# The K stage of an attention and expert layer: transposes before the block's products, their copy before the next exp, and a head pair's sums in four parts

## The edit

The transposes of block `j - 2` are recorded before the products of block `j`, and the exp of block `j` after the copy of those transposes and after the V products, which move from block `j - 3` to `j - 2`. The sums of a head pair become four parts (`least`, `weights`, `most`, `last`), one recorded in each loop pass, after the exp. `k_exp` is the last three lines of the old `k_proj`. The arithmetic is the same.

```diff
+
+            def k_exp(j):
+                bk = j % 3
                 ex_tok[j] = act(eT[j % 3][:], bank[bk], AF.Exp, nb_tok[j], kv_tr.get(j - 3),
                                 bias=nb[:, j:j + 1], acc=zs[:, j:j + 1])
                 btok[bk] = ex_tok[j]
...
+            k_sum = []
+
             def k_final(ch, bk, p):
                 q = slice(NB * ch, NB * ch + NB)
-                (all sums of the pair, recorded here at once)
+                tok = {}
+
+                def least():
+                    a = DV.run(lambda e: e.tensor_reduce(mn[:, ch:ch + 1], nm[:, q], AX.X,
+                                                         ALU.min), kf_tok.get(ch - 1))
+                    tok["s"] = act(sbs[:, q], nm[:, q], AF.Exp, a, bias=mn[:, ch:ch + 1],
+                                   scale=-1.0)
+
+                def weights():
+                    a = tt(DV, zw[:], sbs[:, q], zs[:, q], ALU.mult, tok["s"])
+                    a = DV.run(lambda e: e.reduce_sum(zt[:], zw[:], axis=AX.X), a)
+                    a = DV.run(lambda e: e.reciprocal(rz[:], zt[:]), a)
+                    a = ts(DV, sr[:], sbs[:, q], rz[:, 0:1], ALU.mult, None, None, a)
+                    tok["a"] = ts(DV, kacc[:], bank[bk][:, 0:128], sr[:, 0:1], ALU.mult, None, None,
+                                  a, p)
+
+                def add(b):
+                    tok["a"] = stt(DV, kacc[:], bank[bk][:, 128 * b:128 * (b + 1)], sr[:, b:b + 1],
+                                   kacc[:], ALU.mult, ALU.add, tok["a"])
+
+                def most():
+                    add(1)
+                    add(2)
+
+                def last():
+                    add(3)
+                    btok[bk] = tok["a"]
+                    for h in range(2):
...
+                k_sum.extend([least, weights, most, last])
 
-            for j in range(NJ + 3):
+            for j in range(NJ + 2):
+                if j >= 2:
+                    k_trans(j - 2)
                 if j < NJ:
                     k_proj(j)
-                if 2 <= j < NJ + 2:
-                    k_trans(j - 2)
-                if j >= 3:
-                    k_kv(j - 3)
+                if j >= 2:
+                    k_kv(j - 2)
+                if j < NJ:
+                    k_exp(j)
+                if k_sum:
+                    k_sum.pop(0)()
                 if route and j >= 1:
                     route.pop(0)()
+            for f in k_sum:
+                f()
```

More of the change, by code:

```diff
@@ new lines, in add @@
+                def add(b):
[8 more added lines that the diff above has]
+                    for h in range(2):
+                        r = slice(64 * h, 64 * h + 64)
+                        kf_tok[ch] = tt(DV, kv_sb[r, ch, r], kacc[r, r],
+                                        bv_sb[r, 128 * ch + 64 * h:128 * ch + 64 * h + 64],
+                                        ALU.add, tok["a"], t_const, t_small)
```

## The program it belongs to

```python
qkv = jnp.einsum('bnh,oh->bno', x, w_qkv) + b_qkv      # n = 2048, h = 1024, 16 heads of 64
q, k, v = (split_heads(t) for t in jnp.split(qkv, 3, axis=-1))
q = jax.nn.silu(q)
k = jax.nn.softmax(k, axis=-2)                          # over the tokens
kv = jnp.einsum('bhnd,bhne->bhde', k, v)
out = jnp.einsum('bhnd,bhde->bhne', q, kv)
...                                                     # norm, gate, out projection
...                                                     # experts: top 2 of 8, capacity, gather, product, add
```

## The kernel as it stood

| what | value |
|---|---|
| time, median of 3 runs | 647.52 us (644.43 to 647.86) |
| profiled execution | 645.1 us |
| its span on the slowest core | 643.5 us (630.1 to 643.5 over the cores) |
| busy: TensorE, VectorE, ScalarE | 77%, 41%, 34% of the span |
| K stage | from about 124 to 248 us |
| GpSimd's one-hot products (L632, five) | 15.8 us from 179.4 us on |

### Profiler output for the unedited kernel

One profiled execution on the slowest core, in us unless ns is written; L12 is line 12 of the kernel. 1 busy time (PEld: TensorE's weight loads), 2 busy tenths in 40 slices (PEclk: granted clock), 3 DMA queues, 4 the chain that ended last, 5 costly groups with the idle time before them and its releaser, 6 DMA issues.

```text
span 643.5 us, 9261 instructions; the slowest of 8 cores (630.1 to 643.5 us)
## 1 busy us (share of the span) xinstructions
PE 498.5 (77%) x3136; PEld 253.0 (39%) x3136; DVE 267.0 (41%) x609; ACT 220.4 (34%) x339; POOL 158.4 (25%) x148
## 2 busy tenths in 40 slices
PE   0279989967665776999785469895977788989996
PEld 0145555533332334444342224442443344434442
DVE  0537664465754444146656661101111111125555
ACT  0324444342332332355454433442443444310000
POOL 3214435100081000010001142341432220035551
PEclk9979999989886877999997558899999989999999
DMA  9825982999950003600005235899999997237877
GB/s 160 197 78 170 199 231 52 192 223 214 223 101 1 1 0 48 118 0 1 2 0 87 45 99 127 221 245 199 197 218 193 197 273 213 83 113 234 260 219 254
DMA packets 40054, 91.54 MB, mean 142 GB/s; under 512 B 5632, under 2 KB 7808, under 8 KB 40000
## 3 DMA queue, kind: packets, MB, share of 16 engines
q0 software_dynamic: 21024, 44.39, 39.5%
q1 hardware_dynamic: 16528, 38.04, 18.0%
q10 hardware_dynamic: 2448, 8.42, 3.3%
HBM read 87.77 MB, written 28.57 MB: 181 GB/s over the span
## 4 chain that ended last, share of the span: by engine, by line
PE 48%; DMA 16%; DVE 14%; issue 10%; ACT 6%; another core or an unknown queue 2%; DVEq 1%; POOL 1%; ACTq 0%; POOLq 0%; PEldq 0%; SPq 0%
PE PS L298 43%; DMA stage<-xn_d,tabs 9%; DMA wr<-wv_t 5%; PE PS L302 5%; DVE bst L788 2%; ACT stage L306 2%; DMA wlate<-x_tm 2%; DVE nm L683 2%; DVE kacc L326 1%; ACT e_sb L313 1%; DVE stage L322 1%; ACT vq L306 1%; DVE vq L317 1%; DVE nb L322 1%
## 5 line engine op out<-in xcount | busy, mean ns | idle before, releaser
L298 PE MATMUL PS<-wr,xnt 128*128 128x512 bf16 x512 | 118.9, 386 | 13.5 <-DMA wr<-wv_t 5.1
L298 PE MATMUL PS<-xnt,wr 128*128 128x512 bf16 x512 | 128.4, 400 | 0.8 <-ACT vq L306 0.8
L321 DVE TENSOR_SCALAR stage<-PS,wslot_f 128x512 bf16<-128x512 f32 x36 | 26.9, 750 | 155.3 <-PE PS L298 99.1
L302 PE MATMUL PS<-ident_sb,stage 128*128 128x128 bf16 x576 | 43.7, 226 | 47.5 <-DVE stage L314 25.2
L298 PEld LDWEIGHTS PS<-wr,xnt 128*128 128x128 bf16 x512 | 49.3, 99 | 74.6 <-issue 20.0
L298 PE MATMUL PS<-wr,stage 128*128 128x512 bf16 x288 | 68.2, 393 | 7.2 <-ACT stage L313 6.7
L298 PEld LDWEIGHTS PS<-xnt,wr 128*128 128x128 bf16 x512 | 50.1, 102 | 55.9 <-issue 12.4
L298 PE MATMUL PS<-wlate,stage 128*128 128x512 bf16 x288 | 69.5, 397 | 0.8 <-ACTq L112 0.4
L302 PEld LDWEIGHTS PS<-ident_sb,stage 128*128 128x128 bf16 x576 | 38.1, 101 | 62.4 <-issue 52.9
L874 POOL DMA_INDIRECT stage<-xn_d,tabs x40 | 39.1, 979 | 89.2 <-PE PS L302 73.5
L306 ACT ACTIVATE stage<-PS,wslot_f 128x512 bf16<-128x512 f32 x36 | 24.8, 689 | 82.8 <-PE PS L298 69.0
(11 more groups left out here) (138 smaller groups left out, 546.9 us busy)
## 6 DMA issues: line engine op xcount, KB each, us to landing
wlate<-x_tm SPq DMA_DIRECT2D x20, 512.0 KB, 6.3
eo_d<-stage SPq DMA_DIRECT2D x37, 256.0 KB, 32.7
eo_d<-stage SPq DMA_DIRECT2D x8, 768.0 KB, 36.7
wr<-we POOLq DMA_DIRECT2D x3, 2048.0 KB, 17.3
xn_d<-stage SPq DMA_DIRECT2D x16, 256.0 KB, 6.3
wlate<-we POOLq DMA_DIRECT2D x2, 2048.0 KB
vq<-x_tm SPq DMA_DIRECT2D x8, 512.0 KB
wlate<-we POOLq DMA_DIRECT2D x8, 512.0 KB
```

Source lines behind the costliest of these rows:

```text
L298: return PE.run(lambda e: e.matmul(out, l, r, start=start, stop=stop), *toks, sig=sig)
L302: return PE.run(lambda e: e.transpose(out, in_, ident[:]), *toks, sig=sig)
L321: return lane.run(lambda e: e.tensor_scalar(out, a, s1, None, op0=op0), *toks)
```

## Forecast, written ahead of the run

The prediction took TensorE's waits behind ScalarE's queue order to bound the K stage, where neither TensorE nor VectorE is full. Savings of 7, 6 and 10 us sum to 23, less 2 is 21: 626 us, range 616 to 637.

## On the chip

Run time went down by 4.9%.

The changed kernel takes 615.12 us (median of 4 executions, 612.41 to 616.1) beside 647.29 us for the kernel before: a ratio of 0.9505 with a 95% interval of 0.9462 to 0.9547, or 32.2 us less. In a second set it took 614.72 us, ratio 0.9497 (0.9452 to 0.9543). Executions in which one die ran at a lower TensorE clock than the other are left out of every ratio, and the experiments' traces are read on cores 5 and 7, whose die was not the disturbed one in the traces compared.

The account below looks back on a forecast made before the run.

Parts of the forecast that it names:

- TensorE's wait for the copied transposes: K stage: TensorE's one big wait, for `e_sb`, 36.4 us in 15 waits, put down to queue order.
- 1.7 us at most: K stage: the sums holding VectorE are cut into pieces of at most this length.
- The wait on `nb` no longer reaches TensorE through it: K stage: with the copy ahead of the exp, a late `nb` no longer delays TensorE, which waited 3.80 us.
- about 10 us of 44: Last 44 us of the K stage: a saving of about 10 us.
- 4.3 us for each pair of heads: K stage: a head pair's possible saving, from 15.0 us to 10.7, of it 3.8 wait and some clock.
- The price of a block, 2.66 us: K stage: TensorE time a block takes after the change, 1.89 + 0.39 + 0.38 us.
- The first stretches: K stage: about 7 us of 48 saved beside the routing pieces, about 6 from 172 to 204 us beside GpSimd.
- less 2 for what comes behind: After the K stage: nearly all of the 23 us should reach the end; 2 us are taken off.
- The clock, "some": K stage: part of the 4.3 us a pair, beside 3.8 of wait, comes from TensorE's clock; no size given.
- gathers of the expert stage that give it all back: Later expert stage: self-paced gathers give the 21 us back, time stays at 646 us; chance 0.05 within 0.5%.

Follow-up runs that it names:

- two-part kernel: Against the kernel before, order kept, sums of a head pair in two parts (least maximum and its exp, then all the rest in the next pass): 627.12 us, ratio 0.9687.

## Review

### Why the prediction was partly right and its size wrong

**Direction and place: right.** It forecast a gain by way of TensorE's wait for the copied transposes in the K stage. The kernel fell from 647.3 to 615.1 us, and the K stage alone became 29.6 to 31.0 us shorter on every core.

**The main cause: only half named.** The forecast put the copy ahead of the exp first and the cutting of the sums second. The runs say that the cutting is the main cause: with the sums in four parts and the old order the kernel took 612.9 us (ratio 0.944 to the kernel before), with the new order and the sums whole 642.6 us (0.994). Whole, the sums held VectorE for about 5 us with a 1.6 us wait for ScalarE inside; the next maximum, exp and copy came 4 us late, TensorE waited 3.8 us and then ran eight products in 3.1 instead of 1.9 us. In four parts, of at most 1.5 us in the last stretch of the stage, they fit into VectorE's free time between two maxima. (Beside GpSimd's products the forecast's "1.7 us at most" did not hold: one part took 4.4 us.)

**"The wait on `nb` no longer reaches TensorE through it": this step failed.** `nb` is the small VectorE result that each exp needs, "it" the copy of transposed keys that stood behind a late exp in ScalarE's queue. The sentence holds for the copy ahead of the exp alone: with only that moved, the wait for the copy fell from 36.4 to 1.2 us and the kernel to 626.4 us (0.968). But the change also asks for each copy one block earlier, and a copy just recorded stands behind the exp of the block before. With the change's order and whole sums TensorE still waited 33.5 us for it. The forecast looked at what was moved ahead of the exp and not at what was moved towards it.

**The last stretch, "about 10 us of 44": mis-sized, it was 15.5.** These are the last 11 blocks of the K stage, 44.7 us before and 29.2 after on core 7. Nothing stood in the way there: no routing pieces, no work on GpSimd, hardly any DMA. The forecast's own readings gave more than 10: its 4.3 us for each pair of heads are 11.8 us for 11 blocks, and 44 us less 11 blocks at its price of 2.66 us are 14.7. It took 10, with no row behind the discount. The pair that it read, 15.0 us, was also a mild one: the stretch holds three late exps in its 11 blocks, and after one of them the eight products took 3.62 us, not 3.12.

**The price of a block, 2.66 us: right by luck in part.** 11 times 2.66 is 29.3, beside the measured 29.2 (28.3 on most cores). But it adds up busy times that overlap. Where no wait falls between, the changed kernel goes from one block's products to the next in 2.17 us (198.72 to 200.89 us), and the rest of its price is waits that the change left, 0.79 and 0.50 us in each pair. With the four parts in the old order the same stretch took 26.3 us, 2.39 a block, less than the forecast's price.

**The first stretches: the size near, the reason not.** Forecast were 7 us for the first 13 blocks with the routing pieces, measured 5.2 (45.6 to 40.4); 6 for the next, with GpSimd beside VectorE, measured 8.9 over seven blocks (30.6 to 21.7). The forecast held the first gain small because VectorE is so busy there, and it did rise from 39.6 of 61 us to 44.4 of 56. But that was no floor: with the four parts in the old order the first stretch took 36.3 us. What the changed kernel lacks to that is the price of its new order.

**The sum, 23 and less 2 for what comes behind: 29.6 in the stage.** The stages behind gave back about 2 us in the median (-2.0 to +4.9 over the cores), so that deduction was fair; the miss inside the stage is 5.5 us of the last stretch and 2.9 of the middle one, less the 1.8 by which the first was put too high. The rest, up to the 32.2 us of the medians, is not traced to a step.

**The clock, "some": over a third of the gain.** Products went from 424 to 379 ns in the mean, and 256 x 45 ns are 11.5 us, where the waits themselves gave 17.9; the granted clock on that core went from 0.89 and 0.80 in the two parts of the stage to 1.00. The forecast's 4.3 us a pair leave 0.5 for it beside 3.8 of wait, but in the very pair that it read the products after the wait took 1.2 us more than the others (3.12 against 1.89).

**The other side, gathers of the expert stage that give it all back: did not come.** From the last exp to the end the kernel took 398.4 us before and 400.1 after on core 7.

### What to carry to other kernels

A chain of small dependent operations on a helper engine costs the main engine not its own length but what it delays in a queue that is read in order: cut it, put a piece into each pass where that engine has free time, and leave out of it any wait for a third engine. When an order is changed, write down for each consumer which producer it waits for, how many blocks old that is and what stands ahead of it; moving the consumer up can undo what moving the producer up gave. And take the price of a block from the distance between two blocks that wait for nothing, not from a sum of busy times that overlap, add the waits that the change will leave, and take no discount from it without a row.

### What the runs showed of the hardware

In these traces ScalarE never passed over an operation whose input was late for one that was ready: in the kernel before, the transposes were done by 212.3 us, and their copy ran at 215.34, right after the late exp (from 214.66, 0.69 long); with the new order and whole sums the exp ran from 207.86 us and the copy from 208.54. The Trainium skill, "TensorE: Matmul & The Clock Gate", section "Architectural detail: the array is 16× 32×32, not 1× 128×128", states that the queues of ScalarE and VectorE are strictly first in, first out; the traces agree.

The waits of this case cost twice, once in themselves and once in the clock after them. After waits of 3.8 us in the kernel before, the eight products took 3.12 and 3.62 us (granted clock 0.50, 1.2 GHz, from 216 to 218 us on core 7). After waits of about 2.5 us they took 3.02 us (new order, whole sums, core 7) and 3.04 us (changed kernel, core 0, clock 0.50 from 179 to 182 us), but 1.89 us, at 2.4 GHz, in the changed kernel on core 7, and 1.89 again after the next such wait of the first of these traces. In the two-part kernel three waits of 2.0 to 2.3 us were followed by 2.66 to 3.41 us and one of 2.7 by 1.89. After waits under 1.9 us they took 1.89 on core 7 in all six of the traces read. What decides between the two after a wait of 2 to 2.7 us these runs do not show. On core 7, closing 17.9 us of gaps came with another 11.5 us from the clock.

A tiny VectorE operation can take as long as a GpSimd one that runs beside it. VectorE and GpSimd, changed kernel, core 0:

```profile
168.47 15.79 POOL L632 TENSOR_TENSOR stage<-stage,vals 128x1792 bf16<-128x1792 bf16 x5 [50.22 <-DVE stage L317]
```

```profile
170.91 0.34 DVE L326 SCALAR_TENSOR_TENSOR kacc<-PS,sr,kacc 128x128 f32<-128x128 f32 x1
171.36 3.54 DVE L317 TENSOR_TENSOR kv_sb<-kacc,bv_sb 64x64 bf16<-64x64 f32 x2
174.93 0.69 DVE L683 TENSOR_REDUCE nm<-PS 128x1 f32<-128x512 f32 x1
...
178.62 2.51 DVE L321 TENSOR_SCALAR sr<-sbs,rz 128x4 f32<-128x4 f32 x1
```

The two additions of `kv_sb` take 0.47 us elsewhere and 3.54 here, the scaling of four columns 0.23 and 2.51; the maxima and the sums that read PSUM keep their 0.69 and 0.34 us. One GpSimd operation is 3.18 us long in the mean. The Trainium skill, "SBUF — State Buffer", section "SBUF: two separate sides", describes a port pair that the two engines share and that one holds for a whole instruction while the other is blocked; the 3.54 us beside GpSimd's 3.18 fit that, but no run tested the cause.
